# Memsets placed earlier, an expert's weights loaded earlier, and a bias added by TensorE, in a two-layer decoder

## The edit

GpSimd sets `vc` and both `kb` tiles at the start of its attention program instead of between the rounding casts, and spreads the keys of batch 0 right after each key projection. `b2` becomes one row that is loaded early, and the copy `rest_b` goes. TensorE adds the bias as one more product of each accumulation, a row of ones times the row of `b2`, and VectorE copies the result out. The weights of expert 2 are loaded before the eighth step of stores (and before the retention weights) instead of after the load of `xs`. VectorE no longer waits for its own last copies.

```diff
--- before.py
+++ after.py
@@ -1694,19 +1694,16 @@
                 w.wait_ge(*k.pool.now())
                 e.tensor_scalar(self.bias[n][i][:, :], k.columns.of[col], k.const.parity[:, i:i + 1], None, ALU.mult).then_inc(*self.set.mark(n, i))
         self.attention.pool_set(e, w)
+        w.wait_ge(*k.pool.now())
+        e.memset(self.vc[:, :, :], 1.0).then_inc(*self.set.mark("vc"))
+        for t in self.kb:
+            w.wait_ge(*k.pool.now())
+            e.memset(t[:, :, :], 0.0).then_inc(*self.set.mark("kb"))
         for step, i in self.lead_in():
             if step in self.projections:
                 self.projections[step].pool(e, w, *i)
-                if (step, i) == ("ck", (0, 1)):
-                    w.wait_ge(*k.pool.now())
-                    e.memset(self.vc[:, :, :], 1.0).then_inc(*self.set.mark("vc"))
-                if (step, i) == ("ck", (1, 1)):
-                    for t in self.kb:
-                        w.wait_ge(*k.pool.now())
-                        e.memset(t[:, :, :], 0.0).then_inc(*self.set.mark("kb"))
-                    self.pool_spread(e, w, 0, 0)
-                if (step, i) == ("k", (1, 0)):
-                    self.pool_spread(e, w, 0, 1)
+                if step == "k" and i[1] == 0:
+                    self.pool_spread(e, w, 0, i[0])
             else:
                 if (step, i) == ("vc", 0):
                     self.pool_sets(e, w)
@@ -2025,9 +2022,8 @@
     def __init__(self, k, mem, before, retention):
         self.k, self.before, self.retention = k, before, retention
         sb = lambda n, s, dt=F32: k.sb("mo_" + n, s, dt, mem)
-        self.br, self.b2, self.zero = sb("br", [P, E0]), sb("b2", [P, E0 * D]), sb("zero", [P, D])
+        self.br, self.b2, self.zero = sb("br", [P, E0]), sb("b2", [1, E0 * D]), sb("zero", [P, D])
         self.w1, self.w2 = [sb(f"w1_{i}", [P, FC, HID]) for i in range(3)], [sb(f"w2_{i}", [P, HC, D]) for i in range(3)]
-        self.rest_b = sb("rest_b", [P, E0 // 4, D])
         self.rest, self.rest_o = sb("rest", [P, HC, 4, 32]), [sb(f"rest_o{i}", [P, D]) for i in range(2)]
         self.xg, self.yo = k.dram("xg", (SLOTS + 2 * T, D)), k.dram("yo", (SLOTS + 1, D))
         self.operands = before.operands
@@ -2082,6 +2078,7 @@
         self.before.rows.wait_over(w)
         e.dma_start(self.br[:, :], a["L0_ffn_br"].partition_broadcast(P)).then_inc(*self.loads["br"].mark())
         self.retention.sync_gamma(e)
+        e.dma_start(self.b2[:, :], a["L0_ffn_b2"].rearrange("e d -> (e d)").unsqueeze(0)).then_inc(*self.loads["b2"].mark())
         w.wait_ge(*self.set.at("zero"))
         zrows = SLOTS // E0 // 2
         e.dma_start(self.xg[0:SLOTS, :].rearrange("(p k) d -> p k d", p=zrows),
@@ -2091,6 +2088,7 @@
             self.load(e, w, x)
         for i in range(10):
             if i == 7:
+                self.load(e, w, 2)
                 self.retention.sync_weights(e, w)
             self.operands.sync_step(e, w, i)
         w.wait_ge(*self.loads["scatter"].at(NC - 1, 1))
@@ -2102,11 +2100,6 @@
             if n < len(sizes):
                 last = rs[-1]
                 e.dma_start(self.xs[0:sizes[-1], last, :], self.xg[last * P:SLOTS, :]).then_inc(*self.loads[f"xs{r0}"].mark(r0))
-        e.dma_start(self.b2[:, :], a["L0_ffn_b2"].rearrange("e d -> (e d)").partition_broadcast(P)).then_inc(*self.loads["b2"].mark())
-        for j in range(4):
-            e.dma_start(self.rest_b[32 * j:32 * j + 32, :, :], a["L0_ffn_b2"].rearrange("(g j) d -> j g d", j=4)[j].partition_broadcast(32)).then_inc(
-                *self.loads["b2"].mark("rest", j))
-        self.load(e, w, 2)
         for x in range(E0):
             w.wait_ge(*self.copied.at(x))
             e.dma_start(self.yo[x * CAP:x * CAP + P, :], self.o[x % 2][:, :]).then_inc(*self.loads[f"out{x % 2}"].mark(x))
@@ -2219,11 +2212,12 @@
                     t = e.matmul(ps[:, bank, (m - m0) * 256:(m - m0) * 256 + CAP], w1[:, f, chunk(m)], self.xgT[:, f, x * CAP:(x + 1) * CAP],
                                  start=f == 0, stop=f == FC - 1)
             t.then_inc(*self.up.mark(x, m0))
+        w.wait_ge(*self.loads["b2"].at())
         bank = k.banks.open(w, ("mo_down", x), self.copied.at(x))
         for m in range(HC):
             w.wait_ge(*self.hidden.at(x, m))
-            t = e.matmul(ps[:, bank, 0:D], hT[:, m, 0:P], w2[:, m, :], start=m == 0, stop=m == HC - 1)
-        t.then_inc(*self.down.mark(x))
+            e.matmul(ps[:, bank, 0:D], hT[:, m, 0:P], w2[:, m, :], start=m == 0, stop=False)
+        e.matmul(ps[:, bank, 0:D], k.const.ones[0:1, 0:P], self.b2[0:1, x * D:(x + 1) * D], start=False, stop=True).then_inc(*self.down.mark(x))
 
     def tensor_rest(self, e, w, g):
 
@@ -2232,7 +2226,10 @@
         w.wait_ge(*self.rest_kept.at(4 * g + 3))
         for m in range(HC):
             for j in range(4):
-                t = e.matmul(k.ps[32 * j:32 * j + 32, bank, 0:D], self.rest[:, m, j, :], self.w2[(4 * g + j) % 5][:, m, :], start=m == 0, stop=m == HC - 1)
+                e.matmul(k.ps[32 * j:32 * j + 32, bank, 0:D], self.rest[:, m, j, :], self.w2[(4 * g + j) % 5][:, m, :], start=m == 0, stop=False)
+        for j in range(4):
+            x = 4 * g + j
+            t = e.matmul(k.ps[32 * j:32 * j + 32, bank, 0:D], k.const.ones[0:1, 0:32], self.b2[0:1, x * D:(x + 1) * D], start=False, stop=True)
         t.then_inc(*self.rest_down.mark(g))
 
     def scalar_program(self, e, w):
@@ -2279,14 +2276,10 @@
             w.wait_ge(*self.down.at(x))
             if x > 1:
                 w.wait_ge(*self.loads[f"out{x % 2}"].at(x - 2))
-            w.wait_ge(*self.loads["b2"].at("rest", 3))
-            e.tensor_tensor(self.o[x % 2][:, :], ps[:, banks.of("mo_down", x), 0:D], self.b2[:, x * D:(x + 1) * D], ALU.add).then_inc(*self.copied.mark(x))
+            e.tensor_copy(self.o[x % 2][:, :], ps[:, banks.of("mo_down", x), 0:D]).then_inc(*self.copied.mark(x))
             if x % 4 == 3:
                 w.wait_ge(*self.rest_down.at(x // 4))
-                e.tensor_tensor(self.rest_o[x // 4][:, :], ps[:, banks.of("mo_rest", x // 4), 0:D], self.rest_b[:, x // 4, :], ALU.add).then_inc(
-                    *self.rest_copied.mark(x // 4))
-        w.wait_ge(*self.copied.at(E0 - 1))
-        w.wait_ge(*self.rest_copied.at(E0 // 4 - 1))
+                e.tensor_copy(self.rest_o[x // 4][:, :], ps[:, banks.of("mo_rest", x // 4), 0:D]).then_inc(*self.rest_copied.mark(x // 4))
         self.retention.vector_zero(e, w)
         added = self.rows.added
         for c in range(NC):
```

## What the kernel has to compute

```python
# attention: q, k, v = x @ W + b per head (16 heads of 16), plus the same against the context; softmax; sum; y @ Wp + bp
# mixture of experts: E = 8, K = 2, cap = 154 slots for each expert, D = 256, H = 1024
xg = x[disp_tok].reshape(E, cap, Dm)
h = jax.nn.silu(jnp.einsum('ecd,edh->ech', xg, W1) + b1[:, None, :])
out = jnp.einsum('ech,ehd->ecd', h, W2) + b2[:, None, :]
gated = out * disp_g.reshape(E, cap, 1)
y = jnp.zeros((N, Dm), x.dtype).at[disp_tok].add(gated.reshape(E * cap, Dm))
```

## Baseline

| what | value |
|---|---|
| time, median of 3 runs | 1646.92 us (1646.55 to 1646.98) |
| time of the profiled execution | 1646.98 us |
| its span | 1645.3 us |
| TensorE matmul busy | 1500.8 us (91%) |
| VectorE busy | 864.6 us (53%) |
| ScalarE busy | 712.6 us (43%) |
| GpSimd busy | 567.2 us (34%) |
| chain that ended last | PE 83%, DVE 8%, DMA 3%, ACT 3%, POOL 2%, issue 1% |
| mean granted TensorE clock | 0.941 |

### One profiled run, no edit

The page is one execution under the profiler, slowest core; times in us unless marked ns, Lnnn a source line. Parts: engine busy times, 40 slices in busy tenths (PEclk is TensorE's granted clock), DMA queues, the critical chain, the costliest instruction groups (busy, mean ns, idle before and its releaser), DMA issues.

```text
span 1645.3 us, 24028 instructions
## 1 busy us (share of the span) xinstructions
PE 1500.8 (91%) x9639; PEld 814.0 (49%) x9639; DVE 864.6 (53%) x1805; ACT 712.6 (43%) x1035; POOL 567.2 (34%) x643
## 2 busy tenths in 40 slices
PE   7989989999999997795899999998899999994997
PEld 4668863333333363693553333564233333574997
DVE  3255548888888445104663666335677774212221
ACT  4534323366666644332244445441355556422331
POOL 3033225622222122203021456501367778604111
PEclk9999999999999999797899889997699999995999
DMA  6000020000000017862300001213000000372100
GB/s 204 1 1 1 1 49 7 1 1 1 1 1 1 1 36 265 283 223 60 39 21 1 1 1 44 46 79 115 8 1 1 1 1 26 103 301 88 44 9 12
DMA packets 70801, 85.53 MB, mean 52 GB/s; under 512 B 25024, under 2 KB 56224, under 8 KB 69537
## 3 DMA queue, kind: packets, MB, share of 16 engines
q1 hardware_dynamic: 67857, 76.61, 14.7%
q0 software_dynamic: 2832, 7.38, 1.4%
HBM read 64.86 MB, written 19.51 MB: 51 GB/s over the span
## 4 chain that ended last, share of the span: by engine, by line
PE 83%; DVE 8%; DMA 3%; ACT 3%; POOL 2%; issue 1%; SPq 0%; POOLq 0%; DVEq 0%; ACTq 0%
PE psum L1366 14%; PE psum L1385 9%; PE psum L1331 7%; PE psum L3400 5%; PE psum L2690 4%; PE psum L695 4%; PE psum L2681 3%; PE psum L1407 3%; PE psum L1521 3%; DVE a_nm L1458 2%; PE psum L3411 2%; PE psum L2219 2%; PE psum L361 2%; PE psum L733 2%; PE psum L708 2%; PE psum L2659 2%
## 5 line engine op out<-in xcount | busy, mean ns | idle before, releaser
L1458 DVE TENSOR_REDUCE a_nm<-psum 128x1 f32<-128x512 f32 x384 | 250.8, 685 | 142.4 <-PE psum L1331 101.6
L1458 DVE TENSOR_REDUCE xa_nm<-psum 128x1 f32<-128x512 f32 x256 | 161.8, 682 | 13.1 <-PE psum L1331 10.0
L1420 ACT ACTIVATE xnT<-psum 128x1024 f32<-128x1024 f32 (+1 forms) x104 | 95.3, 960 | 58.8 <-PE psum L1366 52.9
L1420 ACT ACTIVATE a_w<-psum 128x1024 f32<-128x1024 f32 x86 | 83.8, 1022 | 71.9 <-PE psum L1366 57.4
L1366 PE MATMUL psum<-xa_cq,ctxT 32*128 32x512 f32 x512 | 113.4, 635 | 0.8 <-ACT xn L1420 0.8
L1331 PE MATMUL psum<-a2kr,a2qr 32*128 32x512 bf16 x256 | 87.7, 413 | 15.0 <-DVE a_nm L1458 14.3
L1366 PE MATMUL psum<-a2qT,a2kT 32*128 32x512 f32 x512 | 100.6, 624 | 0.0
L1331 PEld LDWEIGHTS psum<-a2kr,a2qr 32*128 32x128 bf16 x256 | 21.0, 92 | 126.8 <-DVE a_nm L1458 110.3
L1420 ACT ACTIVATE xn<-psum 128x1024 f32<-128x1024 f32 (+1 forms) x64 | 59.5, 972 | 49.9 <-PE psum L1366 49.8
L1331 PE MATMUL psum<-xa_ckr,xa_cqr 32*128 32x512 bf16 x256 | 69.6, 387 | 7.6 <-DVE xa_nm L1458 7.3
L1362 PE MATMUL psum<-a_mrow,onesb 3*128 3x512 bf16 x384 | 71.0, 402 | 1.5 <-DVE a_mrow L1480 1.1
(11 more groups left out here) (538 smaller groups left out, 3363.0 us busy)
## 6 DMA issues: line engine op xcount, KB each, us to landing
mo_w<-in_L_ffn_W SPq DMA_DIRECT2D x14, 1024.0 KB, 8.6
sw_wv<-in_L_ffn_w_v SPq DMA_DIRECT2D x4, 2048.0 KB, 18.0
scratch_a2v<-co_stages SPq DMA_DIRECT2D x16, 256.0 KB, 2.4
scratch_a2k<-co_stages SPq DMA_DIRECT2D x16, 256.0 KB, 3.6
a2kT<-scratch_a2k SPq DMA_DIRECT2D x8, 512.0 KB, 8.0
a2v<-scratch_a2v SPq DMA_DIRECT2D x4, 1024.0 KB, 12.0
sw_wp<-in_L_ffn_w_proj SPq DMA_DIRECT2D x4, 1024.0 KB, 20.0
a1li<-in_L_xattn_a_li_w SPq DMA_DIRECT2D x2, 1024.0 KB, 7.4
```

The costliest lines, as they stand in the source:

```text
L1420: e.activation(self.weights(n, c)[:, 2 * jj:2 * jj + 2, lo:S], ps[:, pr:pr + 2, lo:S], ACT.Exp, scale=self.scale).then_inc(*self.weighed.m ...
L1458: e.tensor_reduce(self.nm[n % 3][:, q, part, h:h + 1], view, AX.X, ALU.max, negate=True).then_inc(*self.max_taken.mark(*i))
```

## A guess before measuring

The prediction took TensorE to bound both stages and summed memsets 2, early load 4.5 and bias 4.3 us, less 0.1 for a cheaper copy, to +10.7 us: 1657.6, called 1657.5 us, between 1651 and 1662, slower 0.90.

## On the chip

Run time went up by 0.78%.

| | before | after |
|---|---|---|
| median of 20 runs | 1646.50 us (1628.84 to 1649.92) | 1657.80 us (1646.93 to 1660.94) |
| ratio, 95% interval | | 1.0078 (1.0060 to 1.0095): +12.8 us of 1646.5, +9.9 to +15.6 |
| profiled execution | 1646.98 us, span 1645.3 | 1649.24 us, span 1647.5 |
| its mean granted clock | 0.941 | 0.950 |

What follows compares the result with a forecast made beforehand.

Steps and rivals of the forecast that it cites:

- the bias product on TensorE: Experts and tails on TensorE: one more product costs 0.43 us for each of eight experts, 0.45 for each of two tails; +4.3 us.
- the cheaper copy: End of the experts on VectorE: copying the result out instead of adding the bias saves some 0.1 us.
- The early load: DMA queue: expert 2's 2 MB need 6 us ahead of the value store; most passes through to the expert input load; +4.5 us.
- the load brings nothing: Experts: loading expert 2's weights earlier gains no time, as TensorE never waited for them.
- The missing broadcasts: DMA before the experts: bias broadcasts no longer compete with the expert input load; counted within the +4.5 us, nothing else saved.
- The memsets: Start of attention: GpSimd's clearing delays its first rounding casts from 240.9 to 247.3 us, 248.5 at worst; +2 us.
- the projection behind the first scores: Attention on TensorE: 2 us of projection start at 247.7 instead of 242.5; next scores start near 249.6 instead of 247.56.
- The engines' slack: Before the experts: DMA slack swallows the early load; part of the strongest way to not slower, about 1647.5 us; within 0.2% 0.07, faster 0.03.
- hide under the weight loads: Experts on TensorE: one-row bias products cost nothing beside weight loads; part of the same way to about 1647.5 us.
- the sooner landing of the inputs: Before expert 0: a faster landing of the expert inputs gives 2 us back; part of the same way to about 1647.5 us.

## Review

### Why the prediction came out right, with one term too small and one too large

The kernel became 0.78% slower (0.60% to 0.95%), +12.8 us by the ratio and +11.3 by the medians; the forecast was +10.7 us, a time of 1657.5 us against a median of 1657.80. Where the experts of the mixture end, the two traces stand 12.84 us apart, and this divides into three terms on TensorE's path: the first casts of the attention, the load of the experts' inputs, and the bias products.

- **Main cause: the bias product on TensorE.** It was priced at 4.3 us, 0.43 us for each of eight experts and 0.45 for each of two tails, as one more product among equals. This term was the one too small. In the trace it took 0.62 us for an expert and 0.56 to 0.61 for a tail, and six of the up products behind it 0.19 us more: 8 x 0.62 + 6 x 0.19 + 0.56 + 0.61 = 7.3 us. With the bias on TensorE alone, seven experts and two tails took 67.61 us against 60.93, and the whole time was 8.1 us longer at equal clock (by a line through the times of 71 executions of five kernels over their mean clock). With a bias product of 128 rows, as its neighbours have, it took the predicted 0.43 us and the same stretch 64.82 us. So the product's own work was priced correctly, and 2.8 us of these 6.7 come from its one row: the weight loads pause 0.33 us on both sides of it, where equal shapes load beside the running product. The Trainium skill, TensorEngine Tiling (Array Packing), section Key Properties, says that a change of tiling mode drains the engine. The pauses of 0.33 us would agree with that, but no row of a trace here names a tiling mode or shows the draining, so that the one-row product pays for a change of mode is argued and not shown; shown is that its row count costs 2.8 us in that stretch. The kernel before showed the effect already: its up products took 4.38 us instead of 4.19 where they followed a tail of another shape, and the weight loads of a tail paused in front of it:

```profile
712.96 0.12 PEld L2235 LDWEIGHTS psum<-mo_w,mo_rest 128*32 128x32 f32 x3 [0.33 <-issue]
```

  That row holds the pause that the prediction left out.
- **VectorE gained nothing by it.** The prediction said that the adds lay off the path, as VectorE stood waiting for TensorE in front of them, and that the cheaper copy would save some 0.1 us at the end. The first half held. The last copy took 0.43 us against 0.44 for the add, so nothing was saved.
- **The early load.** The step was that 2 MB ahead of the stores delay them by 6 us, that the chain of stores passes most of it on to the load of the experts' inputs, and that 4.5 us remain. The mechanism held, and the size was one microsecond too large: between the attention and expert 0 the whole change lost 3.4 us, and with the early load alone expert 0 began 3.3 us later. The store behind the weights landed at 650.9 us instead of 644.0, so 5.0 us late beside the 1.9 that came from the attention, and it was issued 5.35 us later and took 7.62 us instead of 6.08. It was the seventh value store; the prediction calls it the sixth. The key stores then needed 14.6 us instead of 15.9, which is where part of the delay was made good, and the piece of the inputs that the chain waits for landed in 6.01 us instead of 6.38. The Trainium skill, DMA: Bandwidth & Descriptors, section Two DMAs through the same engine are not ordered, says that descriptors within one queue of an engine start in order but are pipelined. The 7.62 us against 6.08 of the store behind the weights agree with that order. The prediction's other half, that the load brings nothing as TensorE never waited for expert 2, held too: with it early, the time from expert 1 to the last tail stayed 60.93 us to the hundredth.
- **The missing broadcasts.** The prediction counted them into the load's price, as competitors that leave, without a figure of their own. With only the bias moved, the broadcasts gone and the expert load in its old place, expert 0 began at 680.52 us against 680.54: nothing.
- **The memsets.** Priced at 2 us: 7.6 us of clearing ahead of the first casts, most of it covered by GpSimd's own idle time and by a wait of TensorE for VectorE that was there already. The casts ended at 247.1 us as forecast (247.3, before 240.9), TensorE waited 5.72 us for them where it had waited 3.05 for VectorE, and the stage behind the attention came 1.87 us late, 1.71 us with the memsets moved alone. But the step behind the casts missed. The forecast gave the projection behind the first scores 2 us and had the next scores start near 249.6 us; the projection took 3.78 us, at a granted clock of 0.50 instead of 1.00, and they started at 251.47, 3.91 us late. Two of these came back, as the way from these scores to a later projection took 4.69 us instead of 6.64: before, TensorE had run at 0.50 on it from 249.3 to 253.8 us, and after the change most of the half clock lay ahead of it. The forecast had no clock in it on either side, and the two omissions cancelled: that the term came out near 2 us was luck in this part. How much of it reaches the experts is also less sure than the sum says: with the memsets moved alone, 0.97 us of the 1.71 were left where expert 0 began, and with the early load alone expert 0 began 3.32 us late, 4.3 us together, where the whole change lost 5.31. What makes the difference of 1.0 us stays open.

The errors partly cancelled: +3.0 us in the bias, -1.1 in the load, -0.1 in the memsets, +0.1 for the copy that saved nothing, which leads from 10.7 to the 12.6 that the terms measured, and with 0.2 us of lower clock in expert 0 to the 12.84 of the traces. That the total came so near is luck in part: one of three terms was off by 40% of its true size. The ways in which the prediction saw the kernel end not slower did not come about. The engines' slack did not swallow the load, the one-row product did not hide under the weight loads but cost more than one of 128 rows, and the sooner landing of the inputs gave 0.4 us and not 2.

### What to carry to other kernels

On an engine that bounds the time, moving a small add onto it costs its full price, and a product with one row among products of 128 costs more than its columns: 0.62 us and 0.19 behind it instead of 0.43. If a bias must go there, give it the shape of its neighbours, or leave it on an engine that waits. Before a memset or a load is moved earlier, ask what already stands there in the same in-order queue, and whether anything ever waited for what is moved; here nothing had, and both moves only delayed the first cast and the seventh value store. Here the wait that was added in front of TensorE also moved a stretch at half clock, so its cost is read at the end of the stage (1.87 us) and not at the next row (3.91 us).

### What the runs showed of the hardware that was not expected

The granted clock made more difference between executions of one kernel than the change did. Late in the program the executions part; busy time by stretch, granted clock third from the end, first before and then after:

```profile
1120.00:1220.00 100.00, 88.02 (x401) 32.51 (x404) 61.14 (x113) 34.44 (x46) 36.59 (x40) 0.74 0.14 50
```

```profile
1120.00:1220.00 100.00, 84.26 (x415) 33.61 (x413) 65.89 (x127) 34.65 (x49) 33.46 (x37) 0.88 0.14 50
```

In the execution after, this stretch had 0.88 of the full clock and before 0.74. The distance of the two traces, 12.84 us at the end of the experts, was still 10.0 us at the first load of `a2v` (1137.6 us before, 1147.6 after), 3.2 us at the residual add at 1443.74 us (1446.90 after), and 2.2 us at the end of the spans. The trace with the memsets alone had 0.73 there, those with the load alone and with 128 rows 0.88, and with the bias alone 0.78, so the level goes with no one part of the change. In the same way the first expert's up products took 4.42 or 4.43 us in two executions and 6.12 to 6.45 in four, for the same instructions, after a wait of TensorE of 5.7 to 7.1 us for the inputs, with a clock of 0.50 to 0.54 from 672 to 680 us. What decides when the full clock comes back stays open here. A change of under 1% in such a kernel is read from its stages, or at equal clock, and not from one pair of spans.
